# A mixture-of-experts layer on one core: four routing products later on TensorE, one more drain on GpSimd

### What is the reference?

```python
xprev = jnp.concatenate([shift_state[:, None, :], x[:, :-1]], axis=1)
xk = x + (xprev - x) * time_maa_k
xr = x + (xprev - x) * time_maa_r
e_idx = token_ids.reshape(N) * HASH_PRIME % E
pos = (rank of the token among those of its expert)
keep = pos < C                                  # C = 512, E = 16
expert_in = xk of the kept tokens, by expert and rank     # (E, C, D)
h = square(relu(einsum('ecd,edf->ecf', expert_in, w_key)))  # F = 1024
expert_out = einsum('ecf,efd->ecd', h, w_value)
y = expert_out of the token, 0 if it was dropped
r = sigmoid(einsum('btd,ed->bte', xr, w_recept))
out = x + r * y
```

### What does the change do?

```diff
-    PE_COUNT, PE_DROP, PE_INVERT, PE_SPREAD = 11, 21, 40, 42
-    DVE_ROUTE = (6, 8, 13, 15, 17, 18, 23, 24, 25, 27, 28, 29, 31, 32, 33, 35, 36, 41, 43)
+    PE_COUNT, PE_DROP, PE_INVERT, PE_SPREAD = 12, 22, 41, 44
+    DVE_ROUTE = (6, 8, 14, 16, 18, 19, 24, 25, 26, 28, 29, 30, 32, 33, 34, 36, 37, 42, 45)
...
                 if e + 1 < E:
                     gather_cur(e + 1, ST - 1)
+                if e + 2 == E:
+                    pool.drain()
```

### What does the profiler show before the change?

The page is one execution under the profiler, slowest core; times in us unless marked ns, Lnnn a source line. Parts: engine busy times, 40 slices in busy tenths (PEclk is TensorE's granted clock), DMA queues, the critical chain, the costliest instruction groups (busy, mean ns, idle before and its releaser), DMA issues.

```text
span 902.3 us, 10890 instructions
## 1 busy us (share of the span) xinstructions
PE 879.2 (97%) x3915; PEld 726.7 (81%) x3915; DVE 775.0 (86%) x1060; ACT 379.9 (42%) x582; POOL 544.9 (60%) x485
## 2 busy tenths in 40 slices
PE   6999999999999999999999999999999999999993
PEld 5788888888888888888888888888888888888882
DVE  7999999869898989898989898898989898989841
ACT  4444435555344444434343525352626253535320
POOL 2222206667777777777777777777767676760500
PEclk9999999999999999999999999999999999999997
DMA  9655638765758584848475757666666666672700
GB/s 323 221 178 183 208 127 299 261 211 181 274 168 275 172 269 152 285 138 288 152 275 167 255 185 248 191 235 205 220 221 208 229 215 230 197 239 94 233 12 35
DMA packets 73765, 186.40 MB, mean 207 GB/s; under 512 B 11760, under 2 KB 11760, under 8 KB 73712
## 3 DMA queue, kind: packets, MB, share of 16 engines
q1 hardware_dynamic: 46064, 101.80, 34.5%
q0 software_dynamic: 27648, 83.91, 27.0%
HBM read 152.11 MB, written 33.55 MB: 206 GB/s over the span
## 4 chain that ended last, share of the span: by engine, by line
PE 85%; DVE 10%; issue 3%; DMA 0%; POOL 0%; ACT 0%; SPq 0%; DVEq 0%; POOLq 0%
PE acc L770 28%; PE acc L772 28%; PE acc L771 28%; DVE xr_lo L648 3%; DVE mix L642 2%; DVE mix L639 2%; DMA wr_raw<-w_recept_t 0%; DVE oh_b L588 0%; DVE cum L528 0%; DVE oh_a L591 0%; DVE oh_aw L597 0%; POOL out L359 0%; DVE slot_drop L571 0%; DVE slot_keep L549 0%; DVE onehot L522 0%
## 5 line engine op out<-in xcount | busy, mean ns | idle before, releaser
L770 PE MATMUL acc<-xk_hi,wk_hi 128*128 128x512 f32 x512 | 199.7, 390 | 0.0
L772 PE MATMUL acc<-xk_hi,wk_lo 128*128 128x512 f32 x512 | 199.7, 390 | 0.0
L771 PE MATMUL acc<-wv_lo,h_hi 128*128 128x512 f32 x512 | 199.5, 390 | 0.0
L772 PE MATMUL acc<-wv_hi,h_lo 128*128 128x512 f32 x512 | 199.5, 390 | 0.0
L770 PE MATMUL acc<-wv_hi,h_hi 128*128 128x512 f32 x512 | 199.5, 390 | 0.0
L771 PE MATMUL acc<-xk_lo,wk_hi 128*128 128x512 f32 x512 | 199.4, 389 | 0.0
L437 ACT ACTIVATE hid<-acc 128x512 f32<-128x512 f32 x128 | 76.6, 598 | 266.1 <-PE acc L772 266.1
L352 POOL DMA_INDIRECT pair_even<-pairs,row_pair x128 | 140.5, 1097 | 60.9 <-issue 38.7
L352 POOL DMA_INDIRECT pair_odd<-pairs,row_pair x128 | 140.1, 1095 | 42.7 <-issue 38.7
L359 POOL DMA_INDIRECT out<-xrow,row_tok x64 | 85.0, 1328 | 111.9 <-DVE xrow L697 102.1
L682 DVE TENSOR_TENSOR hid<-hid 128x512 f32<-128x512 f32 x128 | 88.4, 691 | 51.6 <-ACT hid L437 49.8
(11 more groups left out here) (105 smaller groups left out, 1231.9 us busy)
## 6 DMA issues: line engine op xcount, KB each, us to landing
raw<-w_key SPq DMA_DIRECT2D x64, 512.0 KB, 4.8
raw<-w_value SPq DMA_DIRECT2D x64, 512.0 KB, 4.0
xT<-xs_t SPq DMA_DIRECT2D x64, 256.5 KB, 4.1
gates<-gate SPq DMA_DIRECT2D x64, 256.0 KB, 3.1
pair_even<-pairs,row_pair POOLq DMA_INDIRECT x128, 3.3
pair_odd<-pairs,row_pair POOLq DMA_INDIRECT x128, 3.1
wr_raw<-w_recept_t SPq DMA_DIRECT2D x4, 256.0 KB, 5.4
xrow<-x,row_tok POOLq DMA_INDIRECT x64, 5.0
```

What stands on the lines that cost most here:

```text
L770: pe.matmul(bank[:, :], hi, m_hi, start=first, stop=False)
L771: pe.matmul(bank[:, :], hi, m_lo, start=False, stop=False)
L772: return pe.matmul(bank[:, :], lo, m_hi, start=False, stop=last)
```

### How fast was the old version?

| | us |
|---|---|
| median of three runs | 904.63 |
| the profiled execution, own time | 904.02 |
| its span, first to last instruction | 902.3 |
| PE busy | 879.2 (97%) |
| DVE busy | 775.0 (86%) |
| POOL busy | 544.9 (60%) |

### What was expected?

PE was taken to bound the kernel up to its last matmul, then POOL's final drain. From 904.02, less 8.94 (drain) and 0.55 (routing), came 894.5, or 895.1 us on the median's scale; range 893.8 to 901.5.

### Did it help?

The edit saved 1.1% of the run time.

| | before | after |
|---|---|---|
| median, us (4 runs each) | 904.58 | 895.34 (894.18 to 896.28) |
| ratio after / before | | 0.9893, 95% interval 0.9879 to 0.9908 |
| profiled execution: own time, span | 904.02, 902.3 | 894.18, 892.5 |

The change makes the kernel about 1% faster, 9.2 us. The forecast was 895.1.

What follows compares the result with a forecast made beforehand.

Steps and rivals of the forecast that it cites:

- the term of 8.94: Block's end: POOL's last drain pays 0.020 us per DMA since the last drain, so 9.21 shrinks to 0.27 us.
- The added drain costs nothing: Ahead of expert 15's first scatter: 9.1 us, or 14.1 with a landing wait, hidden in POOL's 19.40 us idle time.
- `count` brings 0.17: PE's 1.4 us wait for `totals` goes, but chunk 13 then waits for its `xr_lo`; 0.17 us are left.
- lost at chunk 39: DVE is the bound there, so chunk 39 begins at 117.14 again and the 0.17 us from `count` goes.
- 0.35 at chunk 40: The mix ahead of chunk 40's sigmoid wait is ready 1.27 us sooner, so PE gains 0.35 us.
- 0.2 at `spread`: `spread` moves two chunks later on PE, `tok_f` only about 2.1 us, so the 0.2 us wait goes.
- Collisions: POOL's 18 subtractions meet other DVE operations; DVE's arrival at chunk 39 may shift 0.66 us either way.
- `row_pair` later costs nothing: `row_pair` moves 4.2 us later, expert 0's last pair gather lands at 166.9; 5.9 us remain before DVE reads.
- The likeliest case: Reading (a): the drain pays for each DMA issued since the last drain; 895.1 us, range 893.8 to 896.8, chance 0.76.
- The constant drain (b): Rival: a drain costs the same whenever POOL issued DMAs, so the last stays 9.2 us; 904.1 us, chance 0.11.
- the half-constant (c): Rival: half of the 9.02 us is fixed, so the last drain is about 4.7 us; 899.5 us, chance 0.08.
- The drain that holds DVE: Rival: constant-cost added drain holds the SBUF port shared with DVE, delaying the last expert's `down`; 908.1 us, chance 0.05.

Runs made afterwards that it cites:

- the drain alone: The kernel before with only the added POOL drain, without the new tables: 895.44 us, ratio to before 0.9896.
- the late half alone: The changed kernel with `count`, `count_drops` and the routing's first nine pieces put back where they were before: 896.12 us, measured once.

### Why was the prediction right, by its steps?

- **The drain at the end grows with what POOL issued and shrinks if it is settled earlier.** Right in what the sum needs, and shown by the drain alone. The last drain was put at 0.27 us and took 0.38, so the term of 8.94 measured 8.83. The slope behind it was mis-sized: 0.020 us for each of 448 DMAs was a mean over DMAs of which most had been settled on the way, and 112 DMAs cost as much as 448. It is 0.082 us for each that is left. The error hardly showed, since the slope entered the sum only for the four DMAs behind the added drain; the large figures, 9.21 and near zero, were measured rows.
- **The added drain costs nothing.** Right; it took 8.9 us, a little under the 9.1 to 14.1 put on it, below 19.4 of cover. That the cover is what counts is shown by the kernel with the drain ahead of the last scatter.
- **`count` brings 0.17, and even these are lost at chunk 39.** The first half is right to 0.01 us. The second failed: DVE arrived 0.78 us sooner and chunk 39 didn't wait.
- **0.35 at chunk 40 and 0.2 at `spread`.** Right: the late half alone gave 0.58 for the 0.55.
- **Collisions may move DVE by 0.66 us either way.** The right term, bounded too low for DVE: two collisions less were worth 1.52 us, and six that became dearer cost 0.74. It wasn't too low for PE: -1.0 lies within -1.2 and +0.8. What I hadn't asked is which DVE operations a subtraction of POOL may meet for nothing, and which it slows by more than 0.66.
- **`row_pair` later costs nothing.** Right. It moved to 140.40, 3.2 us later and not 4.2, mostly because DVE was 0.8 ahead; DVE reads expert 0's pairs at 171.77 without a wait.
- **The number.** On the profiled execution's scale the forecast was 894.5 and 894.18 was measured: 0.11 us too much from the drain and 0.45 too little from the tables. That the medians agree to 0.2 us is partly luck, since the four runs of the changed kernel spread by 2.1 us. The likeliest case's own range, 893.8 to 896.8, is wider than the bounds of its sum, which give 894.4 to 896.5; the measured 895.34 lies in both.
- **Rivals.** The constant drain (b), and with it the Trainium skill's rule of about 12 ns (page "VectorE: DVE Perf Modes", section "The DRAIN you can't avoid"), falls with the 0.38 us; the half-constant (c) too, with 0.13 us for one DMA. The drain that holds DVE falls with the rows of 853 to 862 us: 693 and 683 ns in the mean, where before they took 692 and 684. The trace has here what the prediction left open beside the Trainium skill's page "SBUF — State Buffer", section "SBUF: two separate sides": no lock of DVE by a drain.

### What carries over to other kernels?

A program's end may hold a drain that no view of busy time shows: look from the last landing to the end of the span, and if GpSimd has issued many indirect DMAs, put a drain of its own where it idles for longer than about 9 us, ahead of its last few DMAs; the cost is then paid under other work. When waits are moved on an engine that a second one feeds closely, ask at the next close point whether the feeder comes sooner as well, else the gain stays there. And count not only how many collisions of DVE with GpSimd there are, but with which operations: beside the same subtraction of GpSimd a reduce lost nothing here, while a small comparison of 0.20 us took 1.06.

### What did the runs show of the hardware that I had not expected?

- A drain on GpSimd took 0.056 us and 0.082 for each indirect DMA since the last one, up to 112 of them (9.2 us); at 115 it took 4.9, and no number up to 448 took more than 9.2. While data was still on its way, it waited for that as well, and ended 0.17 us (3 DMAs) to 1.18 us (28 DMAs) behind the landing, half the slope.
- A `TENSOR_REDUCE` with one input (2.00 us) and a subtraction of GpSimd (1.04 us) ran side by side at full speed; a mix with two tile inputs (0.75 us) took 1.41 beside the same subtraction (then 1.36). Tiny operations paid the most: the comparison `drop` took 1.06 us in place of 0.20, the scan `empty_incl` 1.06 in place of 0.18, while the subtraction stayed at 1.04 beside `drop`.
